# Two input loads of a decoder layer move from SyncE's queue to ScalarE's

### What is the reference?

```python
x = layernorm(x + attention(x, Wq, Wk, Wv, Wo, q_norm_w, k_norm_w))
x = layernorm(x + state_space(ctx, z=x, in_proj_w, conv_w, ...))
x = layernorm(x + ffn(x, c_fc, c_proj))

def state_space(ctx, z, ...):
    x = einsum('bld,ed->bel', ctx, in_proj_w)          # needs ctx and par
    x = silu(causal_conv(x, conv_w, 4 taps) + conv_b)
    dt_low, B, C = split(einsum('bdl,ed->bel', x, x_proj_w))
    dt = softplus(einsum('brl,dr->bdl', dt_low, dt_proj_w) + dt_proj_b)
    y = scan(state = state * exp(dt * A) + dt * u * B, y = state . C)
    return (y + D * x) * silu(z)
```

### What was edited?

ScalarE issues the loads of `par` and `ctx`, as its first two instructions, ahead of the load of its activation table. SyncE begins with `xT` and goes on with the weights as before.

```diff
@@ @block.sync
         def _(sp):
-            sp.dma_start(par[:, :], params).then_inc(par_in, 16)
-            sp.dma_start(ctx_sb[:, :], ctxT).then_inc(ctx_in, 16)
             sp.dma_start(xT_sb[:, :, :], xT).then_inc(xT_in, 16)
@@ @block.scalar
         def _(act):
+            act.dma_start(par[:, :], params).then_inc(par_in, 16)
+            act.dma_start(ctx_sb[:, :], ctxT).then_inc(ctx_in, 16)
             nc.scalar.preload_act_table_set("natural_log_exp_and_others")
```

### Where does the old version spend its time?

How to read it: one execution, slowest core, us unless ns; L and a number is a source line. 1 busy time by engine, 2 the same in 40 slices (tenths; PEclk the granted TensorE clock), 3 DMA queues, 4 the chain that set the end, 5 groups by cost and what they waited for, 6 DMA issues and landing times.

```text
span 115.4 us, 2069 instructions; the slowest of 8 cores (114.1 to 115.4 us)
## 1 busy us (share of the span) xinstructions
PE 106.9 (93%) x659; PEld 79.4 (69%) x659; DVE 89.5 (78%) x164; ACT 94.0 (81%) x296; POOL 44.8 (39%) x53
## 2 busy tenths in 40 slices
PE   6997599999999997999998999999999997978992
PEld 6883188579678655665756548988696885965891
DVE  0078685664999989799999999999979565865951
ACT  4028979999999989698999969999988979959710
POOL 6200778349452019006098019349770425000000
PEclk9999999999999999999999999999999999999999
DMA  3899496234789899984040023000000000000001
GB/s 98 121 320 284 135 274 237 74 136 91 117 174 256 229 276 304 317 348 170 3 151 31 0 77 111 0 3 0 0 0 0 3 6 0 0 3 6 0 0 45
DMA packets 3837, 12.69 MB, mean 110 GB/s; under 512 B 458, under 2 KB 882, under 8 KB 3698
## 3 DMA queue, kind: packets, MB, share of 16 engines
q1 hardware_dynamic: 3826, 12.55, 38.0%
HBM read 12.40 MB, written 0.16 MB: 109 GB/s over the span
## 4 chain that ended last, share of the span: by engine, by line
PE 44%; DVE 8%; POOL 6%; issue 2%; ACT 1%; DVEq 0%
PE PA L1436 12%; POOL probs L458 6%; PE PD L1417 6%; PE PA L1324 5%; PE PC L1376 4%; PE PD L1400 4%; PE PD L1307 3%; PE PC L1489 2%; PE PD L1412 2%; PE PB L1354 1%; DVE PB L917 1%; PE PB L1506 1%; DVE x L1085 1%; DVE stats L1079 1%; PE PA L1425 1%
## 5 line engine op out<-in xcount | busy, mean ns | idle before, releaser
L458 POOL TENSOR_SCALAR probs<-probs,rsinv 128x256 f32<-128x256 f32 x24 | 16.2, 692 | 27.0 <-DVE rsinv L1058 27.0
L959 DVE TENSOR_TENSOR_SCAN st<-dA,dBu 128x1024 f32<-128x1024 f32 x8 | 18.7, 2332 | 1.9 <-ACT dA L589 1.9
L574 ACT ACTIVATE probs<-PC,nbias,rinv 128x256 f32<-128x256 f32 x32 | 17.6, 563 | 0.2 <-DVE nbias L923 0.2
L1307 PE MATMUL PD<-warm 128*128 128x128 bf16 x238 | 16.1, 231 | 1.0 <-DVE warm L862 1.0
L1307 PEld LDWEIGHTS PD<-warm 128*128 128x128 bf16 x238 | 15.4, 105 | 1.6 <-DVE warm L862 1.0
L1324 PE MATMUL PA<-w_sb,xT_sb 128*128 128x512 f32 x32 | 15.0, 597 | 0.6 <-DMA w_sb<-in_w_qkvT 0.6
L1376 PE MATMUL PC<-kT,qT 128*128 128x256 f32 x64 | 15.3, 380 | 0.0
L513 ACT ACTIVATE square<-qkv 128x128 bf16<-128x128 f32 x48 | 14.2, 303 | 1.1 <-DVE qkv L871 1.0
L1436 PE MATMUL PA<-wo_sb,attnT 128*128 128x256 f32 x64 | 15.1, 379 | 0.0
L1376 PEld LDWEIGHTS PC<-kT,qT 128*128 128x128 f32 x64 | 12.0, 190 | 3.8 <-issue 1.6
L589 ACT ACTIVATE dA<-dt,A 128x255 f32<-128x255 f32 x32 | 13.9, 502 | 0.0
(11 more groups left out here) (162 smaller groups left out, 200.2 us busy)
## 6 DMA issues: line engine op xcount, KB each, us to landing
w_sb<-in_w_qkvT SPq DMA_DIRECT2D x8, 512.0 KB, 6.0
b_all<-b_scratch SPq DMA_DIRECT2D x4, 512.0 KB, 11.2
wo_sb<-in_w_oT SPq DMA_DIRECT2D x1, 2048.0 KB, 19.7
c_all<-c_scratch SPq DMA_DIRECT2D x4, 256.0 KB, 11.5
w_sb<-in_c_fc SPq DMA_DIRECT2D x2, 512.0 KB, 13.3
w_sb<-in_c_projT SPq DMA_DIRECT2D x2, 512.0 KB, 3.5
xT_sb<-in_xT SPq DMA_DIRECT2D x1, 256.0 KB, 6.2
x_sb<-in_x SPq DMA_DIRECT2D x1, 256.0 KB, 19.8
```

Of the source, the lines that this page charges most:

```text
L458: last = nc.gpsimd.tensor_scalar(probs[:, s % 2, t, j], probs[:, s % 2, t, j], rsinv[:, s % 2, t * REP + j:t * REP + j + 1], 1.0, ALU.mult ...
L574: last = nc.scalar.activation(probs[:, s % 2, t, j], PC[:, t, j * L:(j + 1) * L], ACT.Exp, bias=nbias[:, s % 2, k:k + 1], scale=rinv[:, s ...
L959: nc.vector.tensor_tensor_scan(st[:, :, :].rearrange("p n l -> p (n l)"), dA[:, k % 2].rearrange("p n l -> p (n l)"), dBu[:, k % 2].rearra ...
L1307: nc.tensor.matmul(PD[:, 1, 0:P], warm[:, :], warm[:, :], start=True, stop=True)
```

### What were the times without the change?

| what | us |
|---|---|
| median of 3 runs | 117.46 (117.08 to 118.28) |
| the profiled execution's own time | 117.17 |
| its span on the slowest core | 115.4 |
| spans of the 8 cores | 114.1 to 115.4 |
| PE, ACT, DVE, POOL busy | 106.9, 94.0, 89.5, 44.8 |

### What was predicted before the run?

The prediction took a chain beginning with ctx's landing to bound the kernel where the change acts; ctx would be 1.5 us late, some 1.2 us reaching the end: 117.46 + 1.2 = about 118.6 us, range 117.1 to 120.2.

### Faster or slower?

New time over old: 1.042, so slower.

With the change the kernel takes 122.07 us (median of 10 runs, 121.74 to 122.89), against 117.31 us before on the same chip: a ratio of 1.042, 95% interval 1.038 to 1.046. It is slower by 4.8 us.

What follows compares the result with a forecast made beforehand.

Steps and rivals of the forecast that it cites:

- What bounds the start: Kernel start: a chain from ctx's landing through context projection, taps and weight split to the first split projection at 14.49 us.
- What xT and the weights gain is worth nothing: Loads of xT and weights: asked for about 0.9 us earlier, but nothing on the chain waits for them.
- par and ctx lose their place: DMA engines at the start: par and ctx, before alone there, would share them with xT and the first weights.
- The rival: Start loads: par and ctx keep their speed, earlier weights remove later stages' waits, time 116.6 us; no chance of its own.
- The delay of ctx, 1.5 us: Landing of ctx: 1.5 us later, taken between 1.1 us at 303 KB per microsecond and over 1.9 us.
- equal share in bytes: DMA queues at the start: an equal share for xT and first weights, so some 644 KB pass before ctx is complete.
- Of the delay 0.8 comes through: From ctx's landing to the kernel's end: some 1.2 us of the 1.5 us delay was expected to come through.

### Why was the prediction wrong?

It forecast 118.6 us, 1.2 us more than the 117.46 it started from, with a range to 120.2; the kernel took 122.07, 4.8 us more than before.

- **What bounds the start: right.** It named one chain: the landing of ctx, the context projection, VectorE's taps, the split of the second weights on ScalarE and VectorE, the first split projection. The loss is on that chain and nowhere else: on the slowest core the first split projection went from 14.49 to 20.08 us and the span from 115.4 to 121.0, 5.6 us both, and on every core after the change the span ends 100.8 to 100.9 us after that projection starts, and 100.8 to 101.2 before. With the order of the loads changed on one queue alone, so that ctx landed about as late (context projection at a median of 8.48 us), the kernel took 122.33 us.
- **What xT and the weights gain is worth nothing: right.** They were asked for 0.9 us sooner, but the projection of step 0, which reads them, stands behind the context projection in TensorE's order, and on the slowest core it starts at 15.67 us instead of 9.38.
- **par and ctx lose their place: right in kind.** The rival, that they keep their speed on a queue of their own and the time falls to 116.6 us, did not come: ctx took 9.1 us from issue to landing on the slowest core instead of 2.7. With xT and the weights held until ctx had landed by ScalarE's queue the kernel took 118.42 us. With par and ctx back on SyncE's queue, and xT and the first weights on ScalarE's beside them, it took 121.85 and 122.48.
- **The delay of ctx, 1.5 us: this is the step that failed.** It was 4.6 us (median start of the context projection, 4.20 to 8.84 us), and 6.3 on the slowest core. The prediction took an equal share in bytes, some 644 KB before ctx is complete. The DMA engines take turns by packet: in 2.5 us on the slowest core 109 packets of ctx went beside 125 of the weights, of 1 KB against 4 KB, and on the eight cores 1250 to 1633 KB had moved when its last packet started. With the first weights in packets of 1 KB it was 608 to 894 KB, about the number that had been assumed, and the projection started at a median of 5.49 us, 1.3 us later than before. So with those bytes the 1.5 us would have been about right; the bytes were what it had wrong. The Trainium skill (DMA: Bandwidth & Descriptors, Queues, rings and completion order) says that each DMA engine goes round the queues that have work for it and changes over only at the end of a packet. The 109 packets against 125 agree; over the whole passage of ctx on that core it was 128 against 219. Of the 6.3 us there, 1.2 are a last 4-byte packet on ctx's queue that came late, for a reason that stays open.
- **Of the delay 0.8 comes through: too low, by little.** On the slowest core 5.6 of 6.3 us came through, and the 0.7 us between them are VectorE's split, which took 1.23 us instead of 1.93. Before, on that kernel's slowest core, it had met GpSimd's tensor_scalar for the weights of step 2:

```profile
12.23 1.05 POOL L445 TENSOR_SCALAR w_high<-w_sb 128x1024 fp32r<-128x1024 f32 x1 [7.77 <-DMA w_sb<-in_w_qkvT]
12.41 1.93 DVE L897 TENSOR_TENSOR w_low<-w_sb,w_high 128x1024 fp32r<-128x1024 f32 x1 [1.21 <-ACT w_high L615]
```

  In the median of the cores the first split projection moved by 5.3 us (13.59 to 18.89), more than ctx, through the slower context projection and the meeting told below. Behind the first split projection nothing was taken up.
- **Not in the sum: a slower context projection.** After the change all eight cores took 2.06 to 2.07 us for it; before, four of them took 1.1 and four 2.04 to 2.06. VectorE's first tap, which follows it, moved by 5.1 us in the median (5.85 to 10.95), 0.5 more than ctx. The low clock is not shown to be the cause: on three of the cores the granted clock stands at 1.00 meanwhile. With 86 instead of 30 matmuls on zeros ahead of it the projection took 1.1 us on every core, but the kernel 123.7 us: on the slowest core ScalarE's split then started 6.8 us after the first tap instead of 5.1, and the low clock fell on the split projections (0.63 us for a matmul instead of 0.39), so that the rest of the kernel took 103.6 us instead of 100.9. The four cores that kept full clock took 100.8 to 101.0.

The main cause of the 4.8 us, then, is that ctx lands 4.6 us later because the weights' large packets pass beside its small ones. With the change in place and GpSimd held back, so that VectorE does not meet it (next paragraph), the projection still started at 8.50 us in the median and the kernel took 121.55 us, 4.2 us more than before.

One link of the chain was not seen, and it bends the cost. GpSimd splits the weights of step 2, with a tensor_scalar and then a tensor_tensor, as soon as they have landed. Before, VectorE's operations with two inputs in SBUF that lead to the first split projection came ahead of that tensor_tensor; when the chain is late they meet it. The Trainium skill (SBUF — State Buffer, Who interferes with whom) says that such an instruction and a GpSimd instruction that reads SBUF block each other whole, the later one waiting for the earlier. The traces agree: with the small packets VectorE's split, 1.2 us alone, took 3.21 us where it began 0.2 us behind GpSimd's tensor_tensor. The same meeting after the change, on core 1, in VectorE's silu step ahead of the split (0.42 us alone):

```profile
13.12 2.36 POOL L449 TENSOR_TENSOR w_low<-w_sb,w_high 128x1024 fp32r<-128x1024 f32 x1
...
14.13 1.63 DVE L975 SCALAR_TENSOR_TENSOR sig<-conv,sig 128x256 f32<-128x256 f32 x1
...
15.80 0.42 ACT L639 ACTIVATE sig<-sig 128x256 f32<-128x256 f32 x1 [0.71 <-DVE sig L975]
16.12 1.04 ACT L615 ACTIVATE w_high<-w_sb 128x1024 fp32r<-128x1024 f32 x1
```

In seven of the eight cores ScalarE's split starts 4.12 to 4.13 us after GpSimd's tensor_scalar in this way, 0 to 1.5 us later than the 5.1 us after the first tap that it took on every core with GpSimd's tensor_tensor held back; only on core 4, where ctx came last, does ctx set it alone. So lateness is not priced evenly. With small packets (projection at 5.49 us) the kernel took 121.12 us, 3.8 of the 4.8 us; with GpSimd's tensor_tensor also held back until VectorE's split was done, 119.48 us: 2.2 us are left for the delay in that kernel, and the meeting was worth 1.6 (1.2 by the ratios to before, 1.028 and 1.018). With the change itself and GpSimd held back it took 121.55 us, 0.5 us less than without, which the intervals do not resolve.

### What carries over to other kernels?

Here a load on a second queue did not go ahead of the first queue's loads, it went beside them, packet by packet, and rows of 1 KB beside rows of 4 KB got about a fifth of the bytes. What the start of the kernel waits for belongs first on the one queue, with the other loads behind it, and before two loads are put side by side one should compare their row sizes and not only their bytes. Holding the other loads back until it had landed was no better (118.42 us against 117.31). When a chain is moved in time, look for operations of VectorE with two SBUF inputs that have so far run just ahead of GpSimd's: 1 us of lateness cost 2.8 us there, with the small packets.

### What did the runs show of the hardware?

- In a wait of 6.2 us on TensorE the granted clock of core 4 fell to 0.50 (1.2 GHz), the window of 7 to 8 us having a mean of 0.70, until about 14 us, over the end of the wait, the context projection and the first filler matmuls. With more filler before the wait the idle stretch lay ahead of the split projections, and the low clock fell on these.
- The granted clock does not tell all of the matmul's speed at the start: on core 2 of before, with 1.00 in every window, the first 30 matmuls on zeros took 3.38 / 30 = 0.11 us each and the 44 later ones 2.74 / 44 = 0.06, and the context projection took 1.09 to 1.11 us on four cores of before and 2.04 to 2.06 on the others. After the change it took 2.06 to 2.07 us on three cores that also show 1.00.
